# Last FFN gate and up tile in one matmul, the D*h term written into PSUM by ScalarE, and new instruction orders

**Trace summary.** One profiled execution on the slowest core, in us unless ns is written; L12 is line 12 of the kernel. 1 busy time (PEld: TensorE's weight loads), 2 busy tenths in 40 slices (PEclk: granted clock), 3 DMA queues, 4 the chain that ended last, 5 costly groups with the idle time before them and its releaser, 6 DMA issues. The chain is left out here.

```text
span 1909.1 us, 25699 instructions
## 1 busy us (share of the span) xinstructions
PE 1684.5 (88%) x7035; PEld 964.7 (51%) x7138; DVE 1539.7 (81%) x1891; ACT 1398.8 (73%) x4370; POOL 1529.5 (80%) x1284
## 2 busy tenths in 40 slices
PE   3679989999898999999899899989989999998976
PEld 1235454655545465554646455464645546465544
DVE  4988988888888888889888888888888888878422
ACT  5478787786977768787777869777787977867361
POOL 0578888888888888888888898888889888898734
PEclk7789999999999999999999999999999999999988
DMA  3212221313222131222213122221312222121102
GB/s 103 80 47 73 88 75 61 95 40 96 82 84 78 52 91 54 89 75 96 81 52 92 53 90 82 89 79 52 90 55 89 76 82 83 66 85 55 63 7 66
DMA packets 125918, 140.50 MB, mean 74 GB/s; under 512 B 44048, under 2 KB 69456, under 8 KB 125776
## 3 DMA queue, kind: packets, MB, share of 16 engines
q1 hardware_dynamic: 125776, 138.86, 23.8%
HBM read 133.84 MB, written 4.98 MB: 73 GB/s over the span
## 5 line engine op out<-in xcount | busy, mean ns | idle before, releaser
L1149 POOL TENSOR_TENSOR prod<-state,c_rep 128x1024 f32<-128x1024 f32 x256 | 605.4, 2368 | 39.8 <-PE p_y L627 23.7
L1018 DVE TENSOR_TENSOR_SCAN state<-decay,p_drive 128x1024 f32<-128x1024 f32 x256 | 584.6, 2284 | 28.5 <-ACT decay L766 15.2
L627 PE MATMUL p_y<-prod,ident 128*128 128x512 f32 x768 | 391.4, 609 | 10.2 <-POOL prod L1149 5.7
L766 ACT ACTIVATE decay<-delta,a_neg 128x504 f32<-128x504 f32 x512 | 359.3, 725 | 43.4 <-DVE state L1018 42.0
L1008 DVE TENSOR_TENSOR p_drive<-u,p_drive 128x1024 f32<-128x1024 f32 x256 | 312.2, 1220 | 66.4 <-PE p_drive L609 36.2
L898 ACT ACTIVATE ex<-p_ring,nmax 128x64 f32<-128x64 f32 x1024 | 310.1, 369 | 19.8 <-DVE nmax L1068 19.4
L898 ACT ACTIVATION_READ_ACCUMULATOR ex<-p_ring,nmax 128x1 f32 x1024 | 255.4, 262 | 0.0
L728 PE MATMUL p_ring<-x2T,wg 128*128 128x512 f32 x416 | 226.8, 650 | 13.2 <-ACT gh L823 12.3
L1202 POOL TENSOR_TENSOR ex<-ex,rden 128x512 f32<-128x512 f32 x128 | 144.2, 1127 | 94.1 <-DVE rden L1072 94.1
L728 PE MATMUL p_ring<-x2T,wu 128*128 128x512 f32 x416 | 208.9, 603 | 7.5 <-DVE km L1118 6.5
L627 PEld LDWEIGHTS p_y<-prod,ident 128*128 128x128 f32 x768 | 139.6, 194 | 143.8 <-issue 116.9
(11 more groups left out here) (139 smaller groups left out, 3080.1 us busy)
## 6 DMA issues: line engine op xcount, KB each, us to landing
c_rep<-c_rows SPq DMA_DIRECT2D x256, 256.0 KB, 3.6
cwr<-cw_rows SPq DMA_DIRECT2D x64, 256.0 KB, 3.2
ctxT<-in_ctx_t SPq DMA_DIRECT2D x32, 256.0 KB, 5.6
cwr<-cw_rows SPq DMA_DIRECT2D x32, 224.0 KB, 3.1
cwr<-cw_rows SPq DMA_DIRECT2D x32, 192.0 KB, 2.7
cwr<-cw_rows SPq DMA_DIRECT2D x32, 160.0 KB, 2.9
xf<-in_x SPq DMA_DIRECT2D x16, 256.0 KB, 5.9
xb<-in_x SPq DMA_DIRECT2D x16, 256.0 KB, 4.8
```

What stands on the lines that cost most here:

```text
L627: pe.matmul(p_y[1 - first][:], ident[:], prod[:, slot_of(c, n), 1 - first, :], start=False, stop=n == STATE - 1).then_inc(prod_used.sem, 1)
L766: act.activation(decay[:, n % 2, j, :].rearrange("p (b t) -> p b t", t=SEQ)[:, :, 1:], delta[:, c.parity, j, :].rearrange("p (b t) -> p b ...
L1018: dve.tensor_tensor_scan(state[:, slot_of(c, n), :, :].rearrange("p j t -> p (j t)"), decay[:, n % 2, :, :].rearrange("p j t -> p (j t)"), ...
L1149: pool.tensor_tensor(mine, state[:, slot_of(c, n), :, :], c_rep[:, n % C_SLOTS, :].unsqueeze(1).to_broadcast([128, HALVES, T]), ALU.mult). ...
```

**Old kernel.**

| what | value |
|---|---|
| time, median of 3 runs (lowest to highest) | 1911.16 us (1908.84 to 1911.6) |
| time of the profiled execution | 1910.89 us |
| its span in the trace | 1909.1 us |
| TensorE matmul, busy | 1684.5 us, 88% |
| VectorE, busy | 1539.7 us, 81% |
| GpSimd, busy | 1529.5 us, 80% |
| ScalarE, busy | 1398.8 us, 73% |
| mean granted TensorE clock | 0.962 of full |

**Computes.**

```python
# state-space layer: 256 inner channels, 16 states
def step(state, inp):
    h_t, d_t, g_t, B_t, C_t = inp
    dA = jnp.exp(A[None, :, :] * d_t[:, :, None])
    new = dA * state + d_t[:, :, None] * B_t[:, None, :] * h_t[:, :, None]
    y = jnp.einsum('bin,bn->bi', new, C_t) + D * h_t
    return (new, y * g_t)
...
x = _layernorm(x + ssm @ out_w + out_b)
x = _layernorm(x + cross_attention(x, ctx))
# FFN: 8 experts of 176 rows and one shared of 176 rows = 1584 rows
g = jnp.einsum('th,ehi->tei', xf, wg)
u = jnp.einsum('th,ehi->tei', xf, wu)
eo = jnp.einsum('tei,eih->teh', jax.nn.silu(g) * u, wd)
y = jnp.einsum('te,teh->th', cw, eo)
y = y + jax.nn.silu(xf @ wg_s) * (xf @ wu_s) @ wd_s
x = _layernorm(x + y)
```

**Patch.** The 48 up rows of the last tile are put into rows 64 to 111 of the last gate tile, so that one matmul gives both; ScalarE copies the up half to other partitions and GpSimd multiplies. This tile joins those whose product is formed by GpSimd, and tile 5 leaves them for VectorE. The two matmuls of h with the diagonal matrix go: ScalarE writes D times h into the PSUM bank, and the sums of TensorE add to that. All lists of steps are replaced, and a turn now begins at another place of them.

```diff
-ON_POOL = (1, 2, 4, 5, 7, 8, 10)
+ON_POOL = (1, 2, 4, 7, 8, 10, 12)
+REST = FFN_ROWS - 128 * (FFN_TILES - 1)
+SPLIT = FFN_TILES - 1
+UP_AT = 64
...
 ORDER_TEXT = {
     "pe": (
-        "scan.B_row1 front.hid0 tail.up_u9 tail.up_g11 tail.up_u10 tail.up_g12 back.y_sum30 "
...
+        "scan.B_row4 back.q0 scan.y_sum2 scan.y_sum3 back.score0 scan.B_row5 back.score1 back.v1 "
...
+            for j in range(HALVES):
+                pe.matmul(p_y[j][:], ident[:], wattn[:].rearrange("d w o -> d (w o)"),
+                          start=True, stop=True).then_inc(y_open.sem, 1)
...
-            def skip_d(c, i):
-
-                j = 1 - i
-                pe.wait_ge(h_ready.sem, h_ready.at(c.m, j))
-                if c.m >= 1:
-                    pe.wait_ge(yg_ready.sem, yg_ready.at(c.m - 1, i))
-                pe.matmul(p_y[j][:], diag_d[:, j, :], h[:, c.parity, j, :], start=True, stop=False)
-
             def sum_n(c, k):
 
                 n, first = divmod(k, HALVES)
+                if sum_index(k) < HALVES:
+                    pe.wait_ge(skip_ready.sem, skip_ready.at(c.m, first))
...
                         for j in range(FFN_TILES):
...
+                            if i == 0 and g == 0 and j == SPLIT:
+                                pe.wait_ge(gu_ready.sem, gu_ready.at(c.m, ON_POOL.index(SPLIT)))
...
+                            rows = slice(0, REST if j == SPLIT else 128)
...
                 elif name == "up_u":
                     k = ON_POOL.index(i)
-                    p = filled(act, name, i, c.m)
+                    p = filled(act, "up_g" if i == SPLIT else name, i, c.m)
...
+                    if i == SPLIT:
+                        act.activation(us[0:REST, k % 2, :], p[UP_AT:UP_AT + REST, :], ACT.Copy
+                                       ).then_inc(split_ready.sem, 1)
...
+                elif name == "y_d":
+                    j = 1 - i
+                    act.wait_ge(h_ready.sem, h_ready.at(c.m, j))
+                    if c.m >= 1:
+                        act.wait_ge(yg_ready.sem, yg_ready.at(c.m - 1, i))
+                    else:
+                        act.wait_ge(y_open.sem, y_open.at(0, j))
+                    act.activation(p_y[j][:], h[:, par, j, :], ACT.Copy, scale=column(V_D + j)
+                                   ).then_inc(skip_ready.sem, 1)
...
                 elif name == "gu":
                     emptied(pool, "up_g", i, c.m)
+                    rows = slice(0, 128)
+                    if i == SPLIT:
+                        rows = slice(0, REST)
...
+    gate_tiles[:, SPLIT, UP_AT:UP_AT + REST] = up_tiles[:, SPLIT, :REST]
```

More of the change, by code:

```diff
@@ L66 @@
 ROUTED = EXPERTS * EXPERT_I // 128
-ON_POOL = (1, 2, 4, 5, 7, 8, 10)
+ON_POOL = (1, 2, 4, 7, 8, 10, 12)
+REST = FFN_ROWS - 128 * (FFN_TILES - 1)
+SPLIT = FFN_TILES - 1
+UP_AT = 64
+ON_VECTOR = max(j for j in range(FFN_TILES) if j not in ON_POOL)
 ROW_B, ROW_C = RANK, RANK + 3 * STATE
@@ L365, in build @@
         wg = sb("wg", [128, FFN_TILES, 128])
-        wu = sb("wu", [128, FFN_TILES, 128])
+        wu = sb("wu", [128, SPLIT, 128])
         wd = sb("wd", [128, FFN_TILES, 128])
@@ L376, in build @@
         bqs = sb("bqs", [128, 2])
-        diag_d = sb("diag_d", [128, HALVES, 128])
         mhalf = sb("mhalf", [128, GROUPS])
@@ L463, in build @@
         ready_const = signal("ready_const")
-        bv_ready = signal("bv_ready")
+        bv_ready, y_open = signal("bv_ready"), signal("y_open", HALVES)
         consts_v = signal("consts_v")
-        CONSTS = 10
+        CONSTS = 8
         ring_full = [signal(f"ring_full{i}") for i in range(BANKS)]
@@ L490, in build @@
         prod_used = signal("prod_used", SUMS)
+        skip_ready = signal("skip_ready", HALVES)
         yg_ready = signal("yg_ready", 2)
@@ L503, in build @@
         u_copied, gu_ready = signal("u_copied", len(ON_POOL)), signal("gu_ready", len(ON_POOL))
+        split_ready = signal("split_ready")
         LN_IN, LN_OUT = ("mout", "aout", "down"), (x1, x2, x2)
@@ L627, in sum_n @@
                 pe.matmul(p_y[1 - first][:], ident[:], prod[:, slot_of(c, n), 1 - first, :],
-                          start=False, stop=n == STATE - 1).then_inc(prod_used.sem, 1)
+                          start=False, stop=n == STATE - 1, skip_group_check=True
+                          ).then_inc(prod_used.sem, 1)
             def step(name, i, c):
@@ L636, in step @@
                     spread_b(c, i)
-                elif name == "y_d":
-                    skip_d(c, i)
                 elif name == "y_sum":
@@ L725, in step @@
                 elif name in ("up_g", "up_u"):
-                    if name == "up_u" and c.m == 0 and i == 0:
+                    if c.m == 0 and (name, i) in (("up_u", 0), ("up_g", SPLIT)):
                         pe.wait_ge(half_wu.sem, 1)
@@ L741, in step @@
                                 pe.wait_ge(act_ready.sem, act_ready.at(c.m, max(j, ROUTED - 2)))
-                            if i == 0 and g == 0 and j >= ROUTED:
+                            if i == 0 and g == 0 and j == SPLIT:
+                                pe.wait_ge(gu_ready.sem, gu_ready.at(c.m, ON_POOL.index(SPLIT)))
+                            elif i == 0 and g == 0 and j >= ROUTED:
                                 emptied(pe, "up_u", j, c.m)
-                            mm = pe.matmul(p[:, g * D:(g + 1) * D], acts[j][:, (2 * i + g) * 128:(2 * i + g + 1) * 128],
-                                           wd[:, j, :], start=False, stop=j == FFN_TILES - 1)
+                            rows = slice(0, REST if j == SPLIT else 128)
+                            mm = pe.matmul(p[:, g * D:(g + 1) * D],
+                                           acts[j][rows, (2 * i + g) * 128:(2 * i + g + 1) * 128],
+                                           wd[rows, j, :], start=False, stop=j == FFN_TILES - 1)
                 mm.then_inc(ring_full[r].sem, 1)
@@ L857, in step @@
                     if c.m >= 1:
-                        emptied(act, "up_u", FFN_TILES - 1, c.m - 1)
+                        emptied(act, "up_u", ON_VECTOR, c.m - 1)
                     act.activation(kT[:], p[:], ACT.Identity, bias=column(V_BK)).then_inc(free(name, i, c.m), 1)
@@ L936, in step @@
                         emptied(act, "up_g", i - 2, c.m)
-                    act.activation(gt[:, i % 2, :], p[:], ACT.Tanh, scale=0.5).then_inc(gt_ready.sem, 1)
+                    rows = slice(0, REST if i == SPLIT else 128)
+                    act.activation(gt[rows, i % 2, :], p[rows, :], ACT.Tanh, scale=0.5).then_inc(gt_ready.sem, 1)
                 elif name == "up_u":
                     k = ON_POOL.index(i)
-                    p = filled(act, name, i, c.m)
+                    p = filled(act, "up_g" if i == SPLIT else name, i, c.m)
                     if k >= 2:
@@ L944, in step @@
                         act.wait_ge(gu_ready.sem, gu_ready.at(c.m - 1, len(ON_POOL) - 2 + k))
-                    act.activation(us[:, k % 2, :], p[:], ACT.Copy).then_inc(free(name, i, c.m), 1)
+                    if i == SPLIT:
+                        act.activation(us[0:REST, k % 2, :], p[UP_AT:UP_AT + REST, :], ACT.Copy
+                                       ).then_inc(split_ready.sem, 1)
+                    else:
+                        act.activation(us[:, k % 2, :], p[:], ACT.Copy).then_inc(free(name, i, c.m), 1)
                 elif name == "cwT":
@@ L971, in _ @@
                               ALU.mult).then_inc(consts_v.sem, 1)
-            for j in range(HALVES):
-                dve.tensor_scalar(diag_d[:, j, :], ident[:], column(V_D + j), None,
-                                  ALU.mult).then_inc(consts_v.sem, 1)
             dve.tensor_copy(sel_bc[:], sel_bc32).then_inc(consts_v.sem, 1)
@@ L1027, in step @@
                         dve.wait_ge(weights_late.sem, 16 * n_late)
-                        dve.tensor_scalar(wu[:], wu[:], 0.5, None, ALU.mult).then_inc(half_wu.sem, 1)
+                        dve.tensor_scalar(wu[:], wu[:], 0.5, None, ALU.mult)
+                        rest = wg[:, SPLIT, UP_AT:UP_AT + REST]
+                        dve.tensor_scalar(rest, rest, 0.5, None, ALU.mult).then_inc(half_wu.sem, 1)
                     j, pair = divmod(i, 2)
@@ L1117, in step @@
                             emptied(dve, "up_u", last, c.m)
-                    dve.scalar_tensor_tensor(to, gt[:, i % 2, :], 1.0, p[:], ALU.add, ALU.mult
+                    rows = slice(0, 128)
+                    if i == SPLIT:
+                        dve.wait_ge(split_ready.sem, split_ready.at(c.m))
+                        rows = slice(0, REST)
+                    dve.scalar_tensor_tensor(to[rows, :], gt[rows, i % 2, :], 1.0, p[rows, :], ALU.add, ALU.mult
                                              ).then_inc(free(name, i, c.m), 1)
@@ L1212, in step @@
                     emptied(pool, "up_g", i, c.m)
-                    emptied(pool, "up_u", i, c.m)
```

(11 more changed lines are left out.)

**Estimate beforehand.** The prediction took TensorE to bound the turn, though loosely: 3.0 us per turn removed, 48 us over 16 chunks, about 60% gained, so 1911 - 29 = 1882 us, with 8 chances in 10 for 1850 to 1904.

**After the run.** Run time stayed within half a per cent, down by 0.29%.

The changed kernel took 1906.15 us (median of 7 runs, 1902.33 to 1907.69), the kernel before 1911.16 us (1908.84 to 1913.83) beside it: a ratio of 0.9971, with a 95% interval of 0.9959 to 0.9983. It is faster by 0.3%, 5 us, where 29 us were forecast.

A forecast was written before the change was run, and what follows sets the result against it.

The forecast's parts named there:

- The step that failed: Main turns: of 3.0 us TensorE time removed per turn, 1.8 us comes back, 29 us in all.
- The removed matmuls: TensorE, per chunk: two diagonal matmuls, 2.0 us, and one up matmul, 1.0 us; 48 us over 16 chunks.
- the forecast's share of 60%: Main turns: about 60% of the removed TensorE time is gained, as VectorE and GpSimd are nearly as full.
- ScalarE's share: ScalarE: two added writes of about 0.69 us, 1.4 us per turn; at about 87 of 110 us still emptiest.
- the strongest way to a slower kernel: Chunk boundary and last tile: ScalarE waits delay work about 4 us per turn, giving about 1925 us; slower 0.09.

**Why the prediction was wrong.**

**The main cause: TensorE's clock took most of the gain back.** The forecast was 1882 us, 29 us less than before; the kernel took 1906.15 us, 5 us less. The step that failed is that the removed matmul time was carried into the turn at an unchanged clock: the prediction has no term for the granted clock, though the stretches it quoted showed 0.98 and not 1.00. The change did take matmuls out of a stream that bears on the turn, and with the clock held up in both kernels it is worth 17.3 us (1893.85 against 1876.57 us, with three small extra matmuls per chunk in each, put just ahead of the place where the clock falls; some 3 us of it may be what these cost the kernel before). Without them the clock fell to its lower level, 1.2 GHz, behind the second layer norm and the routing: between 200 and 1770 us 10 times for 40.8 us in all in the kernel before, 14 times for 71.4 us in the kernel after, where half of the falls were twice as long. Holding it up gave the kernel before 15 to 17 us and the changed one 27 to 30 us. That difference, about 12 us, is what the 17.3 us lost on their way to 5.

What a fall costs can also be read within one run. With three gate matmuls per chunk done twice in the changed kernel, some main turns had a fall and some had none: turns with 3.4 us at the lower clock were 1.2 to 1.4 us longer than those without (110.3 us), and turns with 6.8 us were 2.8 to 3.0 us longer. At that price, 0.35 to 0.44 us for each us at the lower clock, the 30.6 us more of it in the changed kernel cost 11 to 13 us, which agrees with the 12. The Trainium skill, "TensorE: Matmul & The Clock Gate", section "HAM oscillation — how this bites in real kernels", puts the loss at the time at the lower clock times one half. These turns show somewhat less than that; a single pair in the kernel before shows a little more, 1.9 us for a fall of 3.5 us (112.1 against 110.2 us).

So of the 24 us by which the forecast missed, the clock took about 12. The other 12, from 29 to 17.3 us, go to the two terms that follow.

**The removed matmuls were sized too large.** The prediction took busy time divided by the number of matmuls, 3.0 us per chunk for three. That time holds the pipelined end of each matmul, under which the next one already runs: in a row of matmuls of 512 columns the starts are 0.86 us apart at the full clock (423.62 and 424.47 us in the changed kernel). So 2.6 us per chunk left the stream, 41 us in all and not 48. At the forecast's share of 60% that is 4 us less to gain.

**The share that comes back was put too high.** The prediction took 60%, 1.8 us per turn, because VectorE and GpSimd are nearly as full as TensorE. With the clock held up, putting 2.6 us per chunk back (three gate matmuls done twice) cost 1.3 us per main turn and 19.5 us in all, a half; the whole change gave 17.3 of 41 us, 42%. Which waits keep the rest was not tried. Against the forecast's 60% that is the other 7 us. In the main turns by themselves the change reached 1.9 us per turn at a steady clock, 12 x 1.9 = 23 us over the twelve that were measured. Part went at the end: with the small extra matmuls in both kernels the last two turns, counted between the last three starts of a GpSimd step that comes once per chunk, took 218.3 us after and 208.6 us before. Why the last turns got longer wasn't isolated. TensorE time of the size that was removed costs 19.5 us when it is put back and the whole change is worth 17.3 us, so no gain of the new orders beyond it shows; that it was put back at another place than it was taken from leaves this an argument and not a proof.

**ScalarE's share was right.** Two writes of 0.69 us per chunk were forecast, 0.683 us were measured, and ScalarE stays the emptiest engine of the four at 159 to 161 of 200 us. The danger named as the strongest way to a slower kernel, hand-overs through ScalarE, did not come: in the whole run TensorE's sums waited 0.2 us for the new write, and the only wait put down to the copy of the last tile is one of 0.7 us on VectorE.

**What stays open.** With three small extra matmuls in that stretch no main turn of either kernel had a fall, and twice as much extra TensorE work elsewhere did not do the same (11 falls, 61.2 us). So what TensorE does there matters. Two things differ there in the new order: a wait of 0.82 us in place of 0.43, and both matmuls of 64 rows behind the routing where one came ahead of it. Which of them makes the falls more frequent and longer was not tried apart. Nor do they decide alone: in the changed kernel with gate matmuls done twice, TensorE ran the same steps in two turns, with starts that agree to within 0.03 us over the 50 us ahead of that place, and the clock fell for 6.8 us in one and not at all in the other. What sets them apart, no run here shows.

**What to carry to other kernels.**

Before you credit a change with the matmul time that it removes, lay windows around the dips of the granted clock: though TensorE was busy 92% of a main turn, the dips took some 12 of this change's 17 us, and three filler matmuls of 256 columns in the right place were worth 27 to 30 us where the change alone gave 5. Take the spacing of starts, not the busy time per matmul, as the price of a matmul in a full stream. And an experiment that adds or removes TensorE work must hold the clock fixed, or it measures both at once.

**What the runs showed of the hardware.**

- In the changed kernel the clock fell although the longest wait of TensorE in the stretch ahead was 0.82 us, with transposes and 8-column matmuls around it, and though it is busy 184 of 200 us over the turns.
- With the same 50 us of TensorE's steps ahead, to within 0.03 us, the clock fell in one turn (at 310.4 us) and stayed up in another (around 650 us).
- A turn lost 0.35 to 0.44 us for each us at the lower clock, where some turns of one run had a fall and others none.
- VectorE's work without an operand in PSUM changed its duration between the two orders of the same steps: the convolution taps went from 1056 to 761 ns, the product that forms h from 1756 to 908 ns, delta the other way, from 1331 to 2452 ns. VectorE was 1539.7 us busy before and 1499.7 after. What ran beside them was not varied, and what this did to the time was not tried.
